# Two projections of the next pair moved from step 3 to step 1 of an attention pair

**Profiler page.** How to read it: one execution, slowest core, us unless ns; L and a number is a source line. 1 busy time by engine, 2 the same in 40 slices (tenths; PEclk the granted TensorE clock), 3 DMA queues, 4 the chain that set the end, 5 groups by cost and what they waited for, 6 DMA issues and landing times. The chain is left out here.

```text
span 1211.2 us, 18886 instructions
## 1 busy us (share of the span) xinstructions
PE 1150.7 (95%) x7120; PEld 747.0 (62%) x7120; DVE 801.2 (66%) x1170; ACT 506.9 (42%) x648; POOL 594.9 (49%) x295
## 2 busy tenths in 40 slices
PE   6999999999999998999779999999999999989986
PEld 5555555555555553988566555555555565559965
DVE  4675676766766667776665666676767566777674
ACT  3243444444444445381243434343444344445443
POOL 2166667675656685000103767665657666721001
PEclk9999999999999999899889999999999999999998
DMA  6000000000000021001002000000000000120101
GB/s 162 14 1 15 10 5 14 0 13 0 13 1 14 2 70 70 9 1 48 1 1 83 14 2 14 1 14 0 13 0 14 1 1 1 36 70 9 36 1 35
DMA packets 32981, 24.44 MB, mean 20 GB/s; under 512 B 6160, under 2 KB 31632, under 8 KB 32912
## 3 DMA queue, kind: packets, MB, share of 16 engines
q1 hardware_dynamic: 32912, 23.49, 6.6%
HBM read 21.38 MB, written 2.10 MB: 19 GB/s over the span
## 5 line engine op out<-in xcount | busy, mean ns | idle before, releaser
L506 POOL TENSOR_TENSOR acc<-acc,pb 128x1024 f32<-128x1024 f32 x182 | 448.7, 2465 | 170.8 <-ACT pb L1037 159.5
L654 DVE TENSOR_REDUCE mpart<-ps 128x1 f32<-128x512 f32 x512 | 318.6, 683 | 229.4 <-PE ps L1189 228.7
L1037 ACT ACTIVATE pb<-ps 128x1024 f32<-128x1024 f32 x256 | 262.2, 1027 | 436.7 <-PE ps L1303 436.7
L1217 PE MATMUL ps<-pb,vn 128*64 128x512 f32 x1024 | 247.7, 605 | 5.6 <-ACT o_raw L1008 5.3
L1303 PE MATMUL ps<-pt 64*128 64x512 f32 x1536 | 240.4, 417 | 1.8 <-DVE mpart L654 1.6
L1303 PEld LDWEIGHTS ps<-pt 64*128 64x128 f32 x1536 | 125.2, 184 | 142.3 <-issue 70.5
L1189 PE MATMUL ps<-pt 64*128 64x512 f32 x1536 | 202.6, 394 | 8.1 <-DVE mpart L654 8.0
L1189 PEld LDWEIGHTS ps<-pt 64*128 64x128 f32 x1536 | 144.1, 185 | 44.3 <-DVE mpart L654 6.9
L460 POOL TENSOR_SCALAR veps<-mv 128x4 f32<-128x4 f32 x16 | 6.7, 419 | 280.8 <-DVE mv L595 280.6
L506 POOL TENSOR_TENSOR acc<-pb 128x1024 f32<-128x1024 f32 x32 | 76.4, 2388 | 135.5 <-ACT pb L1037 135.5
L1217 PEld LDWEIGHTS ps<-pb,vn 128*64 128x64 f32 x1024 | 62.5, 136 | 116.8 <-issue 106.3
(11 more groups left out here) (154 smaller groups left out, 1466.9 us busy)
## 6 DMA issues: line engine op xcount, KB each, us to landing
wraw<-in_L_cond_W_qkv_dram SPq DMA_DIRECT2D x32, 192.0 KB, 2.9
xs<-in_x_dram SPq DMA_DIRECT2D x4, 512.0 KB, 4.6
Wof<-in_L_cond_W_out_dram SPq DMA_DIRECT2D x2, 1024.0 KB, 5.4
W1s<-in_L_cond_W_dram SPq DMA_DIRECT2D x2, 1024.0 KB, 4.8
W2s<-in_L_cond_W_dram SPq DMA_DIRECT2D x2, 1024.0 KB, 7.2
out_dram<-xs SPq DMA_DIRECT2D x4, 512.0 KB, 2.9
Wm<-in_L_cond_W_mod_dram SPq DMA_DIRECT2D x2, 512.0 KB, 5.9
x_next<-in_x_dram SPq DMA_DIRECT2D x2, 512.0 KB, 6.9
```

Source lines behind the costliest of these rows:

```text
L506: g_.tensor_tensor(acc[:, c, :, :], other, pb[:, s % 4, :, :], ALU.add).then_inc(presum_done, 1)
L654: v.tensor_reduce(mpart[:, h * TPC + t, kc:kc + 1], ring[bank], AX.X, ALU.max).then_inc(ring_free[bank], 1)
L1037: a.activation(pb[:, s % 4, :, :], st[s % 2 if apart(p, s) else 0], ACT.Exp, scale=DH ** -0.5).then_inc(exp_done, 1)
L1217: i = mm(o_ps[hs, :], vn[par][:, t, hs], pb[:, s % 4, h, :], start=(t == 0), stop=(t == TT - 1))
```

**Starting point.**

| | before |
|---|---|
| median of 3 runs | 1212.61 us (1212.24 to 1213.37) |
| the profiled execution: time, span | 1212.9 us, 1211.2 us |
| TensorE matmul busy | 1150.7 us (95%) |
| VectorE, GpSimd, ScalarE busy | 801.2, 594.9, 506.9 us |
| granted TensorE clock, mean of the span | 0.979 |

**Computes.**

```python
qkv = x @ W_qkv
q, k, v = jnp.split(qkv, 3, axis=-1)
# 16 heads of 64
attn = jnp.einsum('bqhd,bkhd->bhqk', q, k) * scale
attn = jax.nn.softmax(attn, axis=-1)
out = jnp.einsum('bhqk,bkhd->bqhd', attn, v).reshape(Bq, Tq, INNER)
return out @ W_out + b_out
```

**Patch.** The projections 3 and 2 (keys and queries of the second half of the tokens) of the next pair are listed in step 1, behind projections 0 and 1; step 3 has no side item. No instruction's operands or count change apart from the order.

```diff
 SIDE = {
     0: [("max", 1, 2), ("max", 1, 3)],
-    1: [("proj", 0), ("proj", 1)],
+    1: [("proj", 0), ("proj", 1), ("proj", 3), ("proj", 2)],
     2: [("max", 1, 4), ("max", 1, 5)],
-    3: [("proj", 3), ("proj", 2)],
     4: [("max", 1, 6), ("max", 1, 7)],
```

**Effect.** Change in run time: +1.4%.

The changed kernel takes 1229.26 us (median of 4 runs, 1227.83 to 1231.24) where the kernel before, on the same chip, takes 1212.97 us: a ratio of 1.0136, 95% interval 1.0119 to 1.0154. The change costs 16.3 us.

A forecast was written before the change was run, and what follows sets the result against it. TensorE, 95% busy, was taken as the bound in the attention pairs. Twelve pairs at net +1.65 us give 19.8 us, about 18.6 us after a small discount, so 1231.2 us, range 1227.0 to 1234.5.

The forecast's parts named there:

- The projections of step 3 cover a wait: In middle pairs they fill TensorE's time until ScalarE's output-bank copy; the last pair, without them, idles 1.69 us.
- Step 3 shrinks from 4.09 to 2.98 us, step 1 grows by 2.76 us: Per pair, 1.11 us leave step 3 and twelve matmuls at 0.23 us join step 1; net +1.65 us.
- The four projections together do not stall: In step 1, no stall on banks: step 2's maxima come 2.76 us later, VectorE needs 0.69 us per extra subtraction.
- The clock might rise in the pauses: Granted clock 0.979 rising to full returns up to 2% of matmul time, near 1210 us; same 0.03, faster 0.02.
- The sum: Pairs 1 to 6 of both batches, twelve, pay +1.65 us each: 19.8 us, about 18.6 us after a small discount.
- The small discount: Taken off the twelve pairs' 19.8 us, leaving about 18.6 us, since the last pair ran its step faster than pair 4.

**Why the prediction was right, and what was a little off.**

The main cause is shown: moving the two projections out of step 3 left TensorE with nothing to do while ScalarE made the exponential and then copied the output bank. In pairs 1 to 6 of both batches TensorE then stood idle for 1.67 to 1.77 us before the first value product of step 3; the trace has twelve more such waits, 20.6 us. With the copy moved to step 2, and all four projections left in step 1, the waits went and the kernel took 1206.41 us, against 1229.26 with the late copy.

- **The projections of step 3 cover a wait, and the last pair shows its size.** Right. Before the change only the last pair of a batch had an empty step 3, and there TensorE waited 1.69 us. This was a ready-made experiment in the trace of before.
- **Step 3 shrinks from 4.09 to 2.98 us, step 1 grows by 2.76 us.** Right: 2.97 us, and 6.81 against 4.06 us in pair 4, where step 1 before ran from its scores at 273.98 us to its products at 278.04. The net cost is 1.6 us a pair, and the trace agrees over whole stretches: 9.4 us for six pairs in batch 1, 11.2 us in batch 0, the latter with one episode of half clock.
- **The four projections together do not stall.** Right: step 1 ran its 6.81 us without idle time. With two projections left in step 1 and the other two in step 5, the kernel was as slow as, indeed somewhat slower than, the change (1233.65 us). With the copy out of the way, four in a row were 2.8 us faster than two and two (1206.41 against 1209.22 us): TensorE changes less often between kinds of matmul. The traces price that: two projections in a group of their own cost step 3 2.96 us (4.09 with them, 1.13 in the kernel with the early copy, which has neither them nor the wait); added to the group in step 1 they cost 2.75 us (6.81 against 4.06). An estimate from these, 0.21 us in each of 14 pairs, gives 2.9 us. That the saving lies in the change of kind and in nothing else was not tried by itself.
- **The clock might rise in the pauses and give time back.** It did not in the pairs: TensorE's granted clock was 1.00 there before the change already (60 to 434 us and 690 to 1040 us), so there was nothing to gain in these stretches. On the contrary, one of the waits was followed by about 3 us at half clock, 1.2 GHz, which cost about 1.8 us (that pair lost 3.3 us from copy to copy, its neighbours 1.5). The Trainium skill, "TensorE: Matmul & The Clock Gate" (The HAM clock gate), says that the gate passes either half of the clock or all of it; the windows at 1.00 and 0.50 agree.
- **The sum: 18.6 us more, 1231.2 us, with a range of 1227.0 to 1234.5.** 16.3 us and 1229.26 us measured, inside the range, and an interval of 14.4 to 18.7 us (0.0119 and 0.0154 of 1212.97 us) that just takes the sum in. The profiled execution, the slowest of the four, has a span longer by 18.2 us. In it the six pairs of each batch cost 20.5 us in all, 1.8 us of it the slow clock, so 18.7 us come from the mechanism. The small discount for the step of pair 4 being a slow one was right too: from the scores to the products step 3 takes 2.97 us in pair 4 and 2.79 to 2.97 in the twelve pairs. The part behind the last copy was shorter than before by 2.3 us in that execution (1229.4 - 1098.26 = 131.1 us against 1211.2 - 1077.73 = 133.5 us). It holds none of the moved work, and its granted clock was 1.00 in the first 22.3 us, against 0.92 before:

```profile
1077.70:1100.00 22.30, 20.31 (x153) 19.15 (x154) 15.55 (x21) 3.12 (x3) 1.09 (x2) 0.92 0.21 72
```

```profile
1098.30:1120.60 22.30, 20.38 (x167) 19.47 (x168) 16.83 (x26) 3.08 (x3) 1.21 (x2) 1.00 0.21 70
```

  The first line is the kernel before, the second the changed one. So the sum had the pairs right and lacked a term for the clock in the stretches outside them. In the traces of the four other kernels that were run, all of them shifted against the one before as well, this stretch has 0.92, as before, and the part behind the last copy takes 132.7 to 133.4 us; a shift alone does not raise the clock there. Why it was at full speed in this one execution was not tried, and whether it explains the difference in the other runs of the changed kernel (granted clock 0.982 to 0.983, before 0.979 to 0.981) stays open.
- **A forecast that the median does not show.** With only one of the two projections moved, and the other left in step 3, the kernel took 1213.56 us, as long as before (ratio 1.0000, within 0.1%), where 3 us more were forecast. The wait itself came: in all twelve pairs the first product of step 3 starts 0.48 to 0.58 us after the last projection matmul, before 0.31 to 0.32, 2.4 us in all, and the pairs took 2.2 us longer. The rest of the program was 1.5 us shorter in that execution. So the wait was nearly as large as forecast, and it has to be read from distances in the trace, as the time of the whole kernel does not show it.

**What to carry to other kernels.**

Before work is moved out of a slot of a busy engine, ask what it hides: look for a place in the trace where the same slot runs empty already (the last iteration, an edge), and read the wait there. A shared PSUM bank is free when the engine that empties it gets to the copy in its own queue, so the cheap cure can be to move the copy ahead in that queue, here to one step earlier and in front of one exponential (1229.26 to 1206.41 us). The Trainium skill, "Perfetto Trace Analysis" (Optimization Strategies), says to optimise the engine that TensorE waits for; here that meant one step's difference in order and no less work, and it brought the changed kernel from 1.4% slower to 0.6% faster than the one before.

**What the runs showed of the hardware.**

A pause of 1.76 us in matmuls that otherwise ran without a gap was followed by about 3 us at half clock once in the fourteen pauses of the changed kernel's profiled execution, and again once (after 1.77 us) when the projections stood in step 5. The other pauses, of 1.67 to 1.77 us, were followed by products at their usual 1.94 us. So a pause of this length is sometimes priced at twice its own time; the runs do not show what decides it.
